# A language-model tower: the embedding's split skewed by one block, the square roots moved from GpSimd to ScalarE, and the mixer's weights loaded by ScalarE

**Profile.** One profiled execution on the slowest core, in us unless ns is written; L12 is line 12 of the kernel. 1 busy time (PEld: TensorE's weight loads), 2 busy tenths in 40 slices (PEclk: granted clock), 3 DMA queues, 4 the chain that ended last, 5 costly groups with the idle time before them and its releaser, 6 DMA issues. The chain is left out here.

```text
span 1960.4 us, 27457 instructions
## 1 busy us (share of the span) xinstructions
PE 1593.1 (81%) x7934; PEld 978.5 (50%) x7935; DVE 1289.3 (66%) x2532; ACT 919.4 (47%) x1697; POOL 592.5 (30%) x636
## 2 busy tenths in 40 slices
PE   5869899999997799999975796899983589852980
PEld 3432233333333455666654453799971466651760
DVE  3658778888883158888886698466654577645332
ACT  3543667777775266666652218233321344412430
POOL 5430000000000113333222000666637777201736
PEclk9986999999998899999986898899995899975985
DMA  3442411212211000000000500455563233112785
GB/s 104 153 144 63 139 51 54 66 54 62 59 41 32 1 1 1 22 22 22 22 33 32 236 1 1 138 168 169 170 137 116 83 100 100 33 63 56 187 139 178
DMA packets 103667, 159.47 MB, mean 81 GB/s; under 512 B 17485, under 2 KB 82125, under 8 KB 102861
## 3 DMA queue, kind: packets, MB, share of 16 engines
q1 hardware_dynamic: 84366, 105.77, 16.3%
q0 software_dynamic: 19200, 52.45, 11.3%
HBM read 101.15 MB, written 56.62 MB: 80 GB/s over the span
## 5 line engine op out<-in xcount | busy, mean ns | idle before, releaser
L637 DVE TENSOR_REDUCE arena<-ps 128x1 f32<-128x512 f32 x512 | 322.3, 683 | 75.8 <-PE ps L438 72.7
L596 ACT ACTIVATE arena<-ps 128x512 f32<-128x512 f32 x512 | 293.6, 598 | 113.9 <-PE ps L464 107.4
L1543 POOL DMA_INDIRECT arena<-z_dram,arena x208 | 200.3, 963 | 239.1 <-DVEq L93 137.2
L438 PE MATMUL ps<-arena 96*128 96x512 bf16 x512 | 189.4, 401 | 22.3 <-DMA arena<-split_dram 17.1
L464 PE MATMUL ps<-arena 99*128 99x512 bf16 x512 | 196.3, 388 | 8.5 <-DMA arena<-arena 8.3
L1884 POOL DMA_INDIRECT arena<-y_dram,arena x128 | 130.4, 1019 | 42.9 <-issue 35.7
L1794 PE MATMUL ps<-arena 128*128 128x128 f32 x1152 | 141.9, 276 | 0.0
L474 PE MATMUL ps<-arena 128*32 128x512 f32 x1024 | 138.2, 612 | 0.7 <-ACT arena L596 0.3
L1794 PEld LDWEIGHTS ps<-arena 128*128 128x128 f32 x1152 | 136.0, 193 | 0.1
L1011 PE MATMUL ps<-arena 128*128 128x256 f32 x512 | 115.5, 384 | 12.6 <-ACT arena L1108 12.6
L1560 ACT ACTIVATE arena<-ps 128x512 f32<-128x512 f32 x104 | 62.3, 599 | 126.3 <-PE ps L1553 126.2
(11 more groups left out here) (260 smaller groups left out, 3129.6 us busy)
## 6 DMA issues: line engine op xcount, KB each, us to landing
y_dram<-arena SPq DMA_DIRECT2D x104, 256.0 KB, 2.3
arena<-split_dram SPq DMA_DIRECT2D x384, 64.0 KB, 2.3
split_dram<-arena SPq DMA_DIRECT2D x8, 1536.0 KB, 5.4
z_dram<-arena SPq DMA_DIRECT2D x16, 512.0 KB, 3.0
zT_dram<-arena SPq DMA_DIRECT2D x8, 512.0 KB, 2.6
arena<-zT_dram SPq DMA_DIRECT2D x8, 512.0 KB, 7.4
arena<-in_w_gu SPq DMA_DIRECT2D x1, 4096.0 KB, 19.7
out<-arena SPq DMA_DIRECT2D x16, 256.0 KB, 2.5
```

The lines of the kernel that those rows point to most:

```text
L438: pe.matmul(ps[:, i % 3, :], q6[0:SROWS, r, h, qt * P:(qt + 1) * P], k6[0:SROWS, r, h, :], start=True, stop=True).then_inc(s1_done, 1)
L596: act.activation(pT[:, kt % 2, h, :], ps[:, 3 + (g * 16 + c) % 3, :], ACT.Exp).then_inc(exp_done, 1)
L637: dve.tensor_reduce(nmax[:, qt, h:h + 1], ps[:, i % 3, :], AX.X, ALU.max, negate=True).then_inc(max_done, 1)
L1543: pool.indirect_dma_start(out=self.x[:, s, n, :], out_offset=None, in_=self.source, in_offset=bass.IndirectOffsetOnAxis(ap=self.d.tokens[: ...
```

**Timings so far.**

| | before |
|---|---|
| time, median of 3 | 1958.84 us (1956.38 to 1959.88) |
| profiled execution | 1962.27 us, span 1960.4 us |
| granted TensorE clock, mean | 0.906 |
| TensorE matmuls (PE) busy | 1593.1 us, 81% |
| VectorE (DVE) busy | 1289.3 us, 66% |
| ScalarE (ACT) busy | 919.4 us, 47% |
| GpSimd (POOL) busy | 592.5 us, 30% |

**Computes.**

```python
# embedding and projection (float32)
x = emb[tokens] + pos_enc(S, D)[None]
qkv = x @ in_proj_w.T + in_proj_b
# layer norm without gain, ahead of linear attention and of the last experts
(x - mean) / sqrt(var + 1e-5)
# linear attention
def rmsnorm(x, w):
    return w * x * rsqrt(mean(x * x, axis=-1) + 1e-6)
q, k = relu(rmsnorm(q, qn_w)), relu(rmsnorm(k, kn_w))   # sketch
kv = k.T @ v; out = (q @ kv) / (q @ sum(k) + 1e-6)       # sketch, by head
```

**Modification.** In the embedding, ScalarE's second part and VectorE's third part are made one column block later than the first part, and TensorE turns the next batch after all four blocks. The inverse roots of the linear attention become a square root on ScalarE and a reciprocal on VectorE. The weights of the mixer are loaded from ScalarE's queue, one for each of the eight groups of the second pair of batches, in place of all eight from SyncE's queue after the first pair.

```diff
@@ -251,15 +251,23 @@
             def step(b, s, last):
                 if not last:
                     add_positions(b + 1, 1 - s)
+                def third_part(m):
+                    dve.wait_ge(part1, b * 4 + m + 1)
+                    dve.tensor_tensor(parts[:, s, m, 2, :], qr[:, m % 2], parts[:, s, m, 1, :], ALU.subtract).then_inc(part2, 1)
+
                 for m in range(4):
                     dve.wait_ge(part0, b * 4 + m + 1)
+                    if m >= 2:
+                        dve.wait_ge(part2, b * 4 + m - 1)
                     dve.tensor_tensor(qr[:, m % 2], qf[:, m % 2], parts[:, s, m, 0, :], ALU.subtract).then_inc(rest0, 1)
-                    dve.wait_ge(part1, b * 4 + m + 1)
-                    dve.tensor_tensor(parts[:, s, m, 2, :], qr[:, m % 2], parts[:, s, m, 1, :], ALU.subtract).then_inc(part2, 1)
+                    if m >= 1:
+                        third_part(m - 1)
+                third_part(3)
                 for h in range(2):
                     dve.wait_ge(v_done, b * 2 + h + 1)
                     dve.tensor_tensor(V[:, bass.ds(b * TT + 2 * h, 2), :], ps[:, 6 + h, :].rearrange("p (t d) -> p t d", d=D),
                                       b_v.unsqueeze(1).to_broadcast((P, 2, D)), ALU.add).then_inc(v_read, 1)
+                dve.wait_ge(part2, b * 4 + 4)
             batches(dve, add_positions, step)
         def act_embed(act):
@@ -275,15 +283,20 @@
             def step(b, s, last):
                 act.wait_ge(parts_out[s], (b - s) * 8)
+                def second_part(m):
+                    act.wait_ge(rest0, b * 4 + m + 1)
+                    act.activation(parts[:, s, m, 1, :], qr[:, m % 2], ACT.Copy).then_inc(part1, 1)
+
                 for m in range(4):
                     scale = HD ** -0.5 if m < 2 else 1.0
-                    if m == 2 and not last:
-                        keep_turned(b + 1, 1 - s, b * 2)
                     act.wait_ge(qk_done, b * 4 + m + 1)
                     act.activation(qf[:, m % 2], ps[:, 2 + m, :], ACT.Identity, bias=b_qk[:, m:m + 1], scale=scale)
                     act.activation(parts[:, s, m, 0, :], ps[:, 2 + m, :], ACT.Identity, bias=b_qk[:, m:m + 1], scale=scale).then_inc(part0, 1)
-                    act.wait_ge(rest0, b * 4 + m + 1)
-                    act.activation(parts[:, s, m, 1, :], qr[:, m % 2], ACT.Copy).then_inc(part1, 1)
+                    if m >= 1:
+                        second_part(m - 1)
+                if not last:
+                    keep_turned(b + 1, 1 - s, b * 2)
+                second_part(3)
             batches(act, keep_turned, step)
         def pe_embed(pe):
@@ -300,14 +313,14 @@
             def step(b, s, last):
                 pe.wait_ge(xT_ready, b + 1)
                 for m in range(4):
-                    if m == 3 and not last:
-                        turn(b + 1, 1 - s)
                     pe.wait_ge(part0, b * 4)
                     for k in range(KC):
                         mm = pe.matmul(ps[:, 2 + m, :], W_QK[:, k, m * P:(m + 1) * P], xT[:, s, k, :],
                                        start=(k == 0), stop=(k == KC - 1))
                     mm.then_inc(qk_done, 1)
+                if not last:
+                    turn(b + 1, 1 - s)
                 pe.wait_ge(v_read, b * 2)
                 for t in range(TT):
                     for k in range(KC):
@@ -380,11 +393,6 @@
         def sp_attn(sp):
             sp.dma_start(W_O, a["w_o"]).then_inc(wo_in, 16)
-            def load_mixer_weights():
-                sp.dma_start(norms.rearrange("p n d -> p (n d)"), a["norms"].to_broadcast((P, 5 * D))).then_inc(mixer_in, 16)
-                for dst, name in ((turned_norm, "turned_norm"), (b_1, "b_1"), (W_1, "w_1"), (W_2, "w_2"), (vecs, "vecs"), (W_KVR, "w_kvr"), (W_WO, "w_wo")):
-                    sp.dma_start(dst, a[name]).then_inc(mixer_in, 16)
-
             def load(g, u, b):
                 j, r = u % NG, u % RING
@@ -408,10 +416,8 @@
                         spread_maxima(g - 3, (u - 3) % PAIR)
                     load(g, u, pair * 2 + u // NG)
             step(0, True)
-            load_mixer_weights()
             with sp.Fori(1, B // 2) as pair:
                 step(pair, False)
-            sp.wait_ge(mixer_in, 16 * 8)
             for g in range(GROUPS - 3, GROUPS):
                 spread_maxima(g, g % PAIR)
@@ -603,6 +609,12 @@
                 act.wait_ge(tile_turned, tile + 1)
                 act.activation(contextT, ps[:, 7, 256:512], ACT.Copy).then_inc(tile_ready, 1)
+            def load_mixer_weight(u):
+
+                dst, name = ((norms.rearrange("p n d -> p (n d)"), "norms"), (turned_norm, "turned_norm"), (b_1, "b_1"), (W_1, "w_1"), (W_2, "w_2"),
+                             (vecs, "vecs"), (W_KVR, "w_kvr"), (W_WO, "w_wo"))[u]
+                act.dma_start(dst, a[name].to_broadcast((P, 5 * D)) if u == 0 else a[name]).then_inc(mixer_in, 16)
+
             act.sem_inc(exp_done, 1)
             keep_maxima(0, 0, 0)
@@ -617,12 +629,15 @@
                             keep_tile(g - NG)
                         if c == 5 and not (last and u == PAIR - 1):
                             keep_maxima(g + 1, u + 1, pair * 2 + (u - 1) // RING + 1)
+                        if c == 8 and pair == 1:
+                            load_mixer_weight(u)
             step(0, True, False)
             for pair in range(1, B // 2 - 1):
                 step(pair, False, False)
             step(B // 2 - 1, False, True)
             keep_context(GROUPS - 1)
+            act.wait_ge(mixer_in, 16 * 8)
             for t in range(TT):
                 act.wait_ge(tile_turned, (B - 1) * TT + t + 1)
                 act.activation(pT[:, 0, t, 0:D], ps[:, t, 0:D], ACT.Copy).then_inc(tile_ready, 1)
@@ -716,6 +731,7 @@
                 self.rstd_steps = sem(name + "_rstd_steps")
                 self.z_ready = sem(name + "_z_ready")
                 self.scaled = sem(name + "_scaled")
+                self.rooted = sem(name + "_rooted")
                 self.turned = sem(name + "_turned")
                 self.zT_ready = sem(name + "_zT_ready")
@@ -737,20 +753,17 @@
             def dve_norm(self, dve, b, s, wait_slot):
                 wait_slot()
-                dve.wait_ge(self.rstd_steps, b * 2 + 2)
+                dve.wait_ge(self.rooted, b + 1)
+                dve.reciprocal(self.rstd[:, s], self.rstd[:, s]).then_inc(self.rstd_steps, 1)
+                dve.wait_ge(self.rstd_steps, b + 1)
                 for t in range(TT):
                     h = H[:, bass.ds(b * TT + t, 1), :].rearrange("p a d -> p (a d)")
                     last = dve.tensor_scalar(self.z[:, s, t, :], h, self.mv[:, s, t, 0:1], self.rstd[:, s, t:t + 1], ALU.subtract, ALU.mult)
                 last.then_inc(self.z_ready, 1)
-            def pool(self, pool, b, s):
-                root_of_variance(pool, self.rstd[:, s], self.mv[:, s, :, 1], self.stat_steps, b * 2 + 2, self.rstd_steps, b * 2)
-                if self.affine:
-                    gain, shift = self.affine
-                    pool.wait_ge(self.z_ready, b + 1)
-                    pool.tensor_tensor(self.z[:, s], self.z[:, s], gain.unsqueeze(1).to_broadcast((P, TT, D)), ALU.mult).then_inc(self.scaled, 1)
-                    pool.wait_ge(self.scaled, b * 2 + 1)
-                    pool.tensor_tensor(self.z[:, s], self.z[:, s], shift.unsqueeze(1).to_broadcast((P, TT, D)), ALU.add).then_inc(self.scaled, 1)
+            def act_root(self, act, b, s, eps):
+                act.wait_ge(self.stat_steps, b * 2 + 2)
+                act.activation(self.rstd[:, s], self.mv[:, s, :, 1], ACT.Sqrt, bias=eps).then_inc(self.rooted, 1)
             def pe(self, pe, b, s):
                 if self.affine:
@@ -767,14 +780,6 @@
                 act.wait_ge(self.turned, b + 1)
                 wait_slot()
                 act.activation(self.zT[:, s, :, self.pad:], ps[:, 0:KC, :], ACT.Copy).then_inc(self.zT_ready, 1)
-
-        def root_of_variance(pool, rstd, var, ready, count, steps, done):
-
-            pool.wait_ge(ready, count)
-            alone(pool)
-            pool.tensor_scalar(rstd, var, LN_EPS, None, ALU.add).then_inc(steps, 1)
-            pool.wait_ge(steps, done + 1)
-            pool.tensor_tensor(rstd, rstd, mhalf, ALU.pow).then_inc(steps, 1)
         free[0] = PERSIST
@@ -1921,7 +1926,8 @@
         b_out = take(D, at=SHARED + KC * D)
         same_head = take(P, at=SHARED + KC * D + D + P)
         head_of = take(HH)
-        mhalf8 = take(2 * TT).rearrange("p (t n) -> p t n", n=2)
+        eps_norm, eps_rms = take(1), take(1)
+        rms_inverted = sem("rms_inverted")
         f9 = Front("lin")
         qk9 = take(2 * TT * 2 * D).rearrange("p (s t m) -> p s t m", s=2, t=TT)
         v9 = take(2 * TT * KC * (P + 2)).rearrange("p (s t c m) -> p s t c m", s=2, t=TT, c=KC)
@@ -1981,45 +1987,19 @@
                 step(b, b % 2, B - 1 - b, B)
         def pool_linear(pool):
```

(60 more changed lines are left out.)

**Forecast.** The prediction took TensorE to bound all three places changed, with its short idle gaps to be won. 10 + 7 + 23 = 40 us off 1958.84 gave 1919 us, range 1905 to 1938.

**Outcome.** New time over old: 0.9839, so faster.

| | before | after |
|---|---|---|
| time, median | 1959.36 us | 1928.67 us (1926.9 to 1929.29) |
| ratio, 95% interval | | 0.9839 (0.9826 to 0.9853) |
| span of the profiled execution | 1960.4 us | 1926.7 us |
| granted TensorE clock, mean | 0.906 | 0.910 |

A forecast was written before the change was run, and what follows sets the result against it.

The forecast's parts named there:

- three gains, 10 + 7 + 23 us: Savings claimed in the embedding (10 us), the attention (7 us) and the linear stage (23 us), 40 us in all.
- the first term: Embedding: 10 us saved of TensorE's 15.2 us wait for ScalarE's first part of the last column block.
- the two others: 7 us saved in the attention by the mixer's loads, and 23 us in the linear stage by the roots.
- Embedding, 10 us forecast as won: Skewed by one block, ScalarE writes its first part earlier: 10 of 15.2 us saved, GpSimd's gathers keep the rest.
- Mixer's weights, 7 us forecast: Attention: on ScalarE's queue the weights no longer precede the maxima, where TensorE stood 8.3 us once; 7 us saved.
- Linear stage, 23 us forecast: Root on ScalarE and VectorE reciprocal replace GpSimd's power: 23 us of TensorE's 33.7 us idle before Q's transposes saved.
- two reasons why it is less than 33.7: Linear stage: the first batches also need their gathers, and in the others TensorE saturates; 23 us counted.
- the norms' waits for GpSimd: Linear stage: these waits, 23.0 us, were said to mostly overlap with the idle time before Q's transposes.
- The way in which the time could have ended slower: Linear stage: Sqrt shares no table, up to six 1283 ns loads a batch, about 1970 us; chance of slower 0.05.

**Why the prediction was right, and which steps of it were wrong.**

The main cause of the 30.7 us is the linear stage. With nothing but its roots moved, the kernel took 1927.95 us against 1962.62 of the kernel before on the same chip, and the stage shrank from 307.3 to 275.2 us; with the whole change it is 276.2. Of the two other parts, one costs 11 us and the other gives 8 to 10 back. The prediction named 1919 us within 1905 to 1938 from three gains, 10 + 7 + 23 us. By the traces they were -11.4, 9.8 and 31.1 us. That the time fell into the range was in part luck: the first term was 21 us too high, the two others 11 us too low, and 4 us came from stretches that the change does not touch.

**Embedding, 10 us forecast as won: wrong, 11.4 us lost.** The prediction took TensorE's wait for ScalarE's first part (15.2 us) as the bound and said that the gathers would keep only a few us of it. This wait is gone, and all idle time before the QK matmuls went from 17.7 to 7.0 us. The failed step was to leave the gathers' loop without a number and the store out of it. The skew brings the parts to their end 7.9 us after the positions are added, and before it was 11.4, so the 1.5 MB store starts in the middle of the four gathers. The last two of them land 6.2 to 7.1 us after their issue and not 3.3 to 4.3, VectorE waits 6.6 us a batch for them, and the period of a batch goes from 13.8 to about 16.9 us. With the store of the changed kernel held until the gathers had landed, and nothing else altered in it, the period was 13.7 us and the time 1908.38 us, 20 us below the kernel after. With the old embedding and the two other parts of the change, the kernel took 1915.83 us. So without the collision the skew is worth some 7 us, and not by shorter batches, as the prediction had it, since 13.7 us is also the period before: it shortens the work behind the last addition of positions from 38.3 to 32.3 us. With TensorE's turn put back in its old place and the skew kept, the period stayed at 16.5 us in the traced execution; the three others were 6 us shorter, without a trace, and that is open.

The two transfers come from two queues, the gathers from GpSimd's and the store from SyncE's, and while they overlap both take longer, the gathers by about 3 us and the store by 0.8. The Trainium skill, "DMA: Bandwidth & Descriptors", section "Queues, rings and completion order", says that each DMA engine goes round between the queue rows packet by packet. The longer times of both are in line with it; the order of the packets was not looked at.

VectorE is also slower beside GpSimd: during GpSimd's addition of 2.65 us one subtraction of 128x512 took 2.87 us, against 0.69 alone (2.07 before the change, beside the same addition). The Trainium skill, "GPSIMD Engine Reference", in its table of specifications names this contention for VectorE instructions with two SBUF inputs; the trace agrees. After the change some gathers also kept GpSimd busy for 1.40 us and not 0.95; the cause of that is open, as a gather beside a subtraction took 0.95 us before. Neither made the stage slower, since both were there in the kernel with the store held.

**Mixer's weights, 7 us forecast: right, 8 to 10 measured.** The wait of 8.3 us for the row maxima behind 3.7 MB of weights in SyncE's queue is gone, and the attention's matmuls took 432.2 us instead of 442.0. A part of this is a shorter wait for the first loads of Q and K (17.1 us before, 13.9 after). In two kernels with the old embedding that differ only in the mixer's loads, where that wait was 17.0 and 16.5 us, the matmuls took 439.0 and 430.8 us. The eight issues on ScalarE take 0.33 to 0.39 us each, and TensorE has no new wait in this stretch.

**Linear stage, 23 us forecast, 31.1 measured: the mechanism right, the term too small.** The chain was read rightly: TensorE waits for relu, relu for the scaling, the scaling for GpSimd's power. TensorE's idle time before the turn of Q fell from 33.7 to 10.6 us, and these are the 23; that the figure was met so closely is luck too, for the prediction gives two reasons why it is less than 33.7 and no sum. A root and a reciprocal take 0.505 us where 1.86 us of GpSimd were, and the batches went from 26.4 to 28.3 us down to 24.9, also with this root moved alone. The step that missed is that the norms' waits for GpSimd would mostly overlap with it and were put at nothing. TensorE's idle time before the turns of the normed rows fell by 8.4 us (48.5 to 40.1). Of the stage, the norms' roots moved alone took 4.6 us, the mean squares' alone 17.6, both 31.1. As long as either kind of root stays on GpSimd, it stands behind gathers of about 1.25 us each. With the norms' roots left there one early batch took 31.6 us, because VectorE stood 6.4 us for a root of 1 us that GpSimd reached 11 us after its input was ready.

**The way in which the time could have ended slower** was that Sqrt shares no function table with Square, Relu or Copy, with up to six loads a batch. The stage has one load of 1283 ns in all, right behind a wait of 32.4 us, with 24 roots. The Trainium skill, "ScalarE: Activation LUTs", section on table sets, says that cheap functions such as relu, copy and identity are in every set; the trace agrees, and it shows that Square is in one set with Sqrt. The time of about 1970 us named for this case does not follow from its own terms: eight batches of 5 us on top of 1919 are 1959.

**What to carry to other kernels.**

A small operation on an engine that also issues gathers costs its place in the queue more than its length: move all such operations off that engine together, for each one left behind can give back part of the gain. When a skew makes an engine finish sooner, ask what its result triggers: here a store that fell onto the gathers the next batch was waiting for, and one wait that puts the store behind them was worth 20 us. Before the idle time of the bounding engine is counted as gain, the period of every other loop through the stage needs a number of its own.

**What was unexpected of the hardware.**

- Two transfers from different queues that overlap slow each other: gathers of 128 KB landed 6.2 to 7.1 us after their issue beside a 1.5 MB store, 3.3 to 4.3 us in the kernel before, where they did not meet it, and the store took 6.2 and 5.4 us.
- Square, Relu, Copy and Sqrt alternated on ScalarE through eight batches with one table load of 1283 ns.
- A root and a reciprocal of 128x8 took 301 and 204 ns, where GpSimd's power of the same size took 1664 ns and its multiplication and addition of constants 198.
